# Cross-attention and a mixture of experts in one kernel: a reordered front, attention over nine units, contexts computed transposed

### What does this kernel compute?

```python
def attention(query, key, value):              # B=2, H=16, d=8, W=64
    q = rope(query @ q_w.T + q_b) * d ** -0.5
    k = rope(key @ k_w.T + k_b)
    v = value @ v_w.T + v_b
    # position p sees the keys p-64 .. p, and of those only the existing ones (0 .. 76)
    scores = where(mask, -inf, einsum("bhqd,bhqwd->bhqw", q, k_window))
    e = exp(scores - max(scores))
    probs = where(denom > 0, e / denom, 0)     # denom = sum of e
    return einsum("bhqw,bhqwd->bhqd", probs, v_window) @ o_w.T + o_b

def ffn(x):
    scores = softmax(x @ gate_w.T)
    combine = the two largest scores of a token, scaled to a sum of 2.5, else 0
    g = silu(x @ w_gate[e]) * (x @ w_up[e])    # for each expert e
    return sum_e combine[e] * (g @ w_down[e]) + silu(x @ sw_gate) * (x @ sw_up) @ sw_down

x = x + attention(layernorm(x), ctx, ctx)
x = x + ffn(layernorm(x))
```

### Which lines change?

Front. VectorE normalises tiles 3 to 6 before it takes the statistics of tiles 0 to 2, and GpSimd makes the low part of weight 0. TensorE runs 19 matmuls on a tile of zeros ahead of its first transposes and one more behind the keys; up 0 is interleaved with gate 0; the logits stand ahead of the transposes of tiles 0 to 2. ScalarE loads the table of Exp early. The value products move behind unit 1, and ScalarE instead of VectorE takes them from PSUM, without the bias. Gate 1 writes another bank.

Attention. Scores begin one unit later, two softmax steps go to each of the units 4 to 7, the exponentials to unit 8. A context now has the values as stationary and the turned probabilities as moving operand, so it comes out with features on the partitions: a near part is four matmuls of 32 output rows (four column groups of the array), and the denominators are as many matmuls again with a 0/1 matrix. VectorE divides, then adds the value bias as a scalar per partition; the transposes of the context and their copies are gone. The second group's transposes (`turn_x(1)`) stand behind up 13 instead of between gate 13 and up 13.

```diff
         def gate_bank(m):
+            if m == 1:
+                return att[1]
             if m == EXP_UNIT:
-                return value_ps
+                return att[1]
             return att[0] if m > NCH and (m - NCH) % 2 else gate_ps
...
 @block.vector
-            dve.wait_ge(ld_xa, 16)
-            norm_stats([0, 1, 2], NT)
             normalise([3, 4, 5, 6], 3)
-            dve.wait_ge(w_hi_ready, 1)
-            nc.vector.tensor_tensor(w_lo[:, 0, :], w[:, 0, :], w_hi[:, 0, :].bitcast(F32),
-                                    ALU.subtract).then_inc(w0_lo_ready, 1)
+            dve.wait_ge(ld_xa, 16)
+            norm_stats([0, 1, 2], NT)
+            xT_low(0)
             normalise([0, 1, 2], NT).then_inc(xn1_ready, 1)
-            xT_low(0)
+            route_shift(0)
             keys()
-            route_sub(0)
+            route_rank(0)
             route(0)
...
-                cv = ctx_ps[t][0:r, 0:H * (DH + 1)].rearrange("q (h d) -> q h d", h=H)
-                then(nc.vector.reciprocal(rden[0:r, t, :], cv[:, :, DH]))
-                nc.vector.tensor_tensor(cn[0:r, t, :].rearrange("q (h d) -> q h d", h=H), cv[:, :, 0:DH],
-                                        rden[0:r, t, :, None].to_broadcast([r, H, DH]), ALU.mult).then_inc(cn_ready, 1)
+                num, den = ctx_ps[t][:, 0:r], ctx_ps[t][:, DEN:DEN + r]
+                then(nc.vector.reciprocal(rden[:, t, 0:r], den))
+                then(nc.vector.tensor_tensor(shifted[:, t, 0:r], num, rden[:, t, 0:r], ALU.mult))
+                nc.vector.tensor_scalar(cT[:, t, 0:r], shifted[:, t, 0:r], aw["bias"][:, 5:6], None, ALU.add).then_inc(cT_ready, 1)
 @block.scalar
             deviation(3, 7, 1)
             weights_high(0)
+            xT_high(0)
             deviation(NT, NT + 3, 2)
-            xT_high(0)
+            act.wait_ge(sd_ready, 2)
+            nc.scalar.activation(sd[:, NT + 3:NT + 4], sd[:, NT:NT + 1], ACT.Exp)
             weights_high(1)
+            weights_high(2)
+            route_exp(0)
             act.wait_ge(xn1T_ps, 1)
             nc.scalar.copy(xn1T[:], down_ps[0][:, 0:NQ]).then_inc(xn1T_ready, 1)
-            weights_high(2)
-            route_exp(0)
+            weights_high(3)
...
+                if m == 5:
+                    values()
 @block.tensor
+            def keep_warm(n):
+                for _ in range(n):
+                    nc.tensor.matmul(att[2][:, :], idle[:, 0:P], idle[:], start=True, stop=True)
+
+            pe.wait_ge(idle_zeroed, 1)
+            keep_warm(N_WARM)
             pe.wait_ge(ld_c1, 16)
             turn_x(0)
...
                 elif part < 2:
-                    for j in range(4):
-                        n = 4 * part + j
-                        last = nc.tensor.matmul(ctx_ps[t][:, 2 * n * (DH + 1):2 * (n + 1) * (DH + 1)],
-                                                probT[:, p % 2, j * P:(j + 1) * P], vpair[:, t, n].rearrange("r e d -> r (e d)"),
-                                                start=(n == 0), stop=False, skip_group_check=True)
+                    shift = slice(16 - 16 * part, 48 - 16 * part)
+                    for a, b in (num, den):
+                        for c in range(4):
+                            values_ = cc["near1"][:, shift] if a else vpair[:, t, 4 * part + c, shift]
+                            last = nc.tensor.matmul(ctx_ps[t][32 * c:32 * c + 32, a:b], values_, probT[:, p % 2, c * P:(c + 1) * P],
+                                                    start=(part == 0 and a == 0), stop=False, skip_group_check=True)
                 else:
-                    for j in range(2):
-                        last = nc.tensor.matmul(ctx_ps[t][:, j * w_:(j + 1) * w_], probT[0:R2, p % 2, j * P:(j + 1) * P],
-                                                vbd2[:, t, j].rearrange("r h d -> r (h d)"), start=False, stop=True, skip_group_check=True)
+                    for a, b in (num, den):
+                        for j in range(2):
+                            shift = slice(16 - 16 * j, 144 - 16 * j)
+                            last = nc.tensor.matmul(ctx_ps[t][:, a:b], cc["far1"][0:R2, shift] if a else vbd2[:, t, j, shift],
+                                                    probT[0:R2, p % 2, j * P:(j + 1) * P], start=False, stop=(j == 1), skip_group_check=True)
...
-                    if i == 2 * NCH - 2:
-                        turn_x(1)
...
                 if m == NCH - 1:
+                    turn_x(1)
+                    down(NCH - 4)
                     turn_xr()
                     logits(1)
...
-EXP_UNIT = 7
+EXP_UNIT = 8
-SCORES_AT = [6, 9, 11, 12]
-SOFTMAX_AT = [6, 7, 8, 9, 9, 10, 11, 11, 12]
+SCORES_AT = [8, 11, 13, 15]
+SOFTMAX_AT = [8, 8, 10, 10, 12, 12, 14, 14, 16]
 ATTENTION = {i: [("scores", j)] for j, i in enumerate(SCORES_AT)} | {
-    15: [("turn_probs", 0), ("turn_probs", 1), ("down", EXP_UNIT - 4), ("context", 0), ("turn_probs", 2), ("context", 1)],
-    16: [("turn_probs", 3), ("context", 2)],
-    17: [("turn_probs", 4), ("context", 3), ("turn_ctx", 0)],
-    18: [("turn_probs", 5), ("context", 4), ("project", 0)],
-    19: [("context", 5)],
-    20: [("context", 6), ("turn_ctx", 1)],
-    21: [("project", 1)],
-    22: [("turn_ctx", 2)],
-    23: [("project", 2)],
+    19: [("turn_probs", 0), ("turn_probs", 1), ("down", EXP_UNIT - 3), ("context", 0), ("turn_probs", 2), ("context", 1)],
+    20: [("turn_probs", 3), ("context", 2)],
+    21: [("turn_probs", 4), ("context", 3), ("project", 0)],
+    22: [("turn_probs", 5), ("context", 4)],
+    23: [("context", 5), ("context", 6)],
+    24: [("project", 1), ("project", 2)],
 }
```

More of the change, by code:

```diff
@@ L76 @@
 ATT_ROWS = [128, 128, 64]
-NQ = sum(ATT_ROWS)
-QCOL = [0, 128, 256]
+NPOS = 160
+NQ = NB * NPOS
 KEY2 = 128 - WINDOW
@@ L96 @@
 C1, C1_W = columns(ident=P, half=8, eps=1, thr=E * E)
-C2, C2_W = columns(cosk=NB * S_CTX, sink=NB * S_CTX, m16=H, m4=4, m8=H2, valid=1, cosq=NQ, sinq=NQ)
-AW, AW_W = columns(ctxT=NB * S_CTX, kw=D, kws=D, vw=D, ctx2T=NB * R2, ctx1T=NB * P, bias=5, gw=E, qw=D, qws=D, ow=D)
+C2, C2_W = columns(cos=NPOS, sin=NPOS, m16=H, m4=4, near1=48, far1=144, valid=1)
+AW, AW_W = columns(ctxT=NB * S_CTX, kw=D, kws=D, bias=6, gw=E, vw=D, ctx2T=NB * R2, ctx1T=NB * P, qw=D, qws=D, ow=D)
+N_WARM, N_FILL = 19, 1
 AW_PARTS = [0, AW["vw"][0], AW["qw"][0], AW_W]
@@ L176, in build @@
         end_ps = [bank[3], bank[7]]
-        scores_ps = [*att, bank[4]]
+        scores_ps = [*att, down_ps[0], *att, bank[4], att[0]]
         route_ps = (att[2], att[1])
         pT_ps = [att[2], att[0]]
-        ctx_ps = [att[1], bank[4], att[1]]
-        TC, PC = 256, 384
+        ctx_ps = [bank[4], att[1], att[2]]
+        DEN, PC = 128, 384
         ld_xf, ld_xa, ld_x7 = sem("ld_xf"), sem("ld_xa"), sem("ld_x7")
@@ L365, in _ @@
             pool.wait_ge(ld_c1, 16)
-            pool.wait_ge(ld_values, 16)
+            pool.wait_ge(xn_ready, 4)
+            weights_low(0)
+            pool.wait_ge(ld_keys, 16)
             then(nc.gpsimd.tensor_copy(gw_hl[:, 0:E], aw["gw"]))
@@ L371, in _ @@
             block_keys()
+            weights_low(3)
             for m in range(2 * NCH):
-                for n in SPLIT_AT.get(m, []):
+                for n in LOW_SPLIT_AT.get(m, []):
                     weights_low(n)
@@ L376, in _ @@
                     block_last_keys()
-                if m == 6:
+                if m == 3:
+                    pool.wait_ge(ld_x7, 16)
+                    add_ob(7, 8)
+                if m == 8:
                     block_last_values()
-                if m == 8:
                     pool.wait_ge(xn1_ready, 1)
                     add_ob(0, 3)
-                if m == 1:
+                if m == EXP_UNIT + 1:
                     make_rstd(7, 8)
@@ L410, in xrT_copy, with values @@
                 nc.scalar.copy(xrT[:, 1, :], att[2][:, :]).then_inc(xrT_ready, 1)
+            def values():
+                act.wait_ge(v_ps, 1)
+                act.wait_ge(pair_blank, 2)
+                nc.scalar.copy(v2[:], value_ps[0:R2, NB * D:2 * NB * D].rearrange("k (b d) -> k b d", b=NB))
+                for e in range(2):
+                    rows_ = slice(KEY2 * e, KEY2 * e + KEY2)
+                    pairs = value_ps[rows_, 0:NB * D].rearrange("k (n e d) -> k n e d", e=2, d=DH)
+                    last = nc.scalar.copy(vpair[rows_, :, :, 16 + e * DH:16 + (e + 1) * DH].rearrange("k b j d -> k (b j) d"), pairs[:, :, e, :])
+                last.then_inc(v_ready, 1)
             def route_exp(g):
@@ L474, in _ @@
                         attend_exp(range(3))
-                    for step, n in ATTENTION.get(i, []):
-                        if step == "turn_ctx":
-                            ctxT_copy(n)
                 if m == NCH - 1:
                     xT_high(1)
-                for c in SPLIT_AT.get(m, []):
+                for c in HIGH_SPLIT_AT.get(m, []):
                     weights_high(c)
@@ L579, in route, with rope @@
```

(96 more changed lines are left out.)

115 lines of the change are left out of this document (54 added, 61 removed).

### Where does the old version spend its time?

The page is one execution under the profiler, slowest core; times in us unless marked ns, Lnnn a source line. Parts: engine busy times, 40 slices in busy tenths (PEclk is TensorE's granted clock), DMA queues, the critical chain, the costliest instruction groups (busy, mean ns, idle before and its releaser), DMA issues.

```text
span 98.1 us, 1427 instructions
## 1 busy us (share of the span) xinstructions
PE 83.3 (85%) x421; PEld 63.2 (64%) x421; DVE 79.1 (81%) x174; ACT 54.5 (56%) x105; POOL 58.1 (59%) x55
## 2 busy tenths in 40 slices
PE   0001999998589999989999999999999999999970
PEld 0001787754355577968877688877878787787860
DVE  1077958998999999396799899997785889998980
ACT  0604479896406399944625448698524557546700
POOL 0030555887970949393999985700027999499500
PEclk9999999999999999999999999999999999999999
DMA  2699896105991000000000000000499700000003
GB/s 48 198 366 406 325 414 259 40 7 168 423 330 51 0 0 3 0 0 0 0 7 0 0 3 0 0 0 7 66 362 374 251 25 0 0 0 0 0 0 107
DMA packets 4199, 10.40 MB, mean 106 GB/s; under 512 B 592, under 2 KB 2128, under 8 KB 3936
## 3 DMA queue, kind: packets, MB, share of 16 engines
q1 hardware_dynamic: 3328, 9.21, 26.6%
q10 hardware_dynamic: 864, 1.11, 3.3%
HBM read 9.76 MB, written 0.56 MB: 105 GB/s over the span
## 4 chain that ended last, share of the span: by engine, by line
PE 64%; ACT 14%; DVE 7%; DMA 6%; issue 4%; ACTq 1%; DVEq 0%
PE bank L852 12%; PE bank L813 11%; PE bank L814 10%; PE bank L815 10%; DMA xr<-x_tiles 6%; PE bank L859 6%; ACT L435 3%; ACT sg L435 2%; PE bank L957 2%; ACT near L426 2%; ACT w_hi L402 2%; PE bank L788 2%; ACT hid_hi L442 2%; DVE hid_lo L674 2%; PE bank L910 1%
## 5 line engine op out<-in xcount | busy, mean ns | idle before, releaser
L355 POOL TENSOR_TENSOR hid<-raw,spread 128x512 f32<-128x512 f32 x22 | 34.4, 1579 | 16.9 <-DMA spread<-comb_rows 10.0
L435 ACT ACTIVATE sg<-bank 128x512 f32<-128x512 f32 (+1 forms) x28 | 16.7, 598 | 24.3 <-PE bank L815 24.1
L674 DVE TENSOR_TENSOR hid_lo<-hid,hid_hi 128x512 fp32r<-128x512 f32 (+1 forms) x27 | 24.7, 919 | 1.7 <-ACT hid_hi L442 1.7
L813 PE MATMUL bank<-xT_hi,w_hi 128*128 128x512 f32 (+1 forms) x55 | 22.9, 416 | 0.6 <-DVE hid L667 0.4
L814 PE MATMUL bank<-xT_lo,w_hi 128*128 128x512 f32 (+1 forms) x55 | 21.8, 396 | 0.0
L815 PE MATMUL bank<-xT_hi,w_lo 128*128 128x512 f32 (+1 forms) x55 | 21.7, 395 | 0.0
L323 POOL TENSOR_TENSOR w_lo<-w,w_hi 128x384 fp32r<-128x384 f32 x13 | 14.2, 1101 | 7.0 <-ACT w_hi L402 7.0
L667 DVE TENSOR_TENSOR raw<-sg,bank 128x512 f32<-128x512 f32 x22 | 15.0, 681 | 4.1 <-ACT sg L435 2.6
L442 ACT CAST hid_hi<-hid 128x512 fp32r<-128x512 f32 (+1 forms) x27 | 16.5, 616 | 0.5 <-DVE hid L667 0.5
L813 PEld LDWEIGHTS bank<-xT_hi,w_hi 128*128 128x128 f32 (+1 forms) x55 | 10.3, 187 | 4.4 <-issue 1.5
L815 PEld LDWEIGHTS bank<-xT_hi,w_lo 128*128 128x128 f32 (+1 forms) x55 | 10.2, 186 | 2.6
(11 more groups left out here) (137 smaller groups left out, 124.1 us busy)
## 6 DMA issues: line engine op xcount, KB each, us to landing
spread<-comb_rows SPq DMA_DIRECT2D x2, 1024.0 KB, 8.7
w<-wall SPq DMA_DIRECT2D x2, 768.0 KB, 11.6
spread<-comb_rows SPq DMA_DIRECT2D x2, 768.0 KB, 5.2
spread<-comb_rows SPq DMA_DIRECT2D x4, 256.0 KB, 3.7
w<-wall SPq DMA_DIRECT2D x1, 576.0 KB, 10.3
c_sb<-c SPq DMA_DIRECT2D x1, 488.5 KB, 7.4
w<-wall SPq DMA_DIRECT2D x1, 384.0 KB, 8.5
outT<-xrT SPq DMA_DIRECT2D x3, 128.0 KB, 6.3
```

Of the source, the lines that this page charges most:

```text
L355: nc.gpsimd.tensor_tensor(hid[:, m % 4, :], raw[:, m % RAW, :], spread[:, min(c - NSH, E), :], ALU.mult).then_inc(scaled, 1)
L435: nc.scalar.activation(sg[0:wc, m % 3, :], gate_bank(m)[0:wc, :], ACT.Silu).then_inc(silu_done, 1)
L674: nc.vector.tensor_tensor(hid_lo[0:wc, m % 4, :], hid[0:wc, m % 4, :], hid_hi[0:wc, m % 4, :].bitcast(F32), ALU.subtract).then_inc(lo_done, 1)
L813: nc.tensor.matmul(dst, wh, xT_hi[:, g, :], start=True, stop=False)
```

### What were the times without the change?

| | |
|---|---|
| time, median of 3 runs | 99.77 us (99.47 to 99.84) |
| the profiled execution, its own time | 99.95 us |
| its span in the profile | 98.1 us |
| TensorE busy | 83.3 us (85%) |
| VectorE busy | 79.1 us (81%) |
| GpSimd busy | 58.1 us (59%) |
| ScalarE busy | 54.5 us (56%) |
| chain that ended last, by engine | PE 64%, ACT 14%, DVE 7%, DMA 6%, issue 4% |

### What was expected?

Bounds: transposes waiting for normalised rows in the front, TensorE and VectorE both nearly full in the scores stretch. Gains 1.8 + 0.3 + 0.9 + 0.6 - 0.7 = 2.9 us gave 96.9 us, range 94.6 to 99.3.

### Did it help?

The edit cost 13.9% of the run time.

The changed kernel takes 113.69 us (113.03 to 116.59), against 99.63 us: 1.139 times the time before, 95% interval 1.133 to 1.145. The run of 116.59 us had a lower mean clock than the other three (0.910 against 0.939), and the ratio leaves it out. The profiled execution took 113.66 us, its span is 111.9 us. TensorE is busy 95.2 us in place of 83.3, and the mean granted clock is 0.939 in place of 1.00.

A forecast was written before the change was run, and what follows sets the result against it.

The forecast's parts named there:

- The front: From the first transposes through gates 0 and 1: rest of gate 0 about 1.8 us sooner, gate 1 saves an estimated 0.3.
- The scores stretch: Where scores and softmax run: value additions leave VectorE, softmax steps are spread, VectorE stays the limit; 0.9 us saved, an estimate.
- The stretch behind: After the changed parts: full of matmuls, so it keeps its length and the gains ahead of it remain.
- The contexts: Near parts save 1.2 us by overlapping column groups, far ones return 1.0, three transposes go: together an estimated 0.6 saved.
- The turn of the groups: Second group's transposes come after up 13, so its logits wait for ScalarE and VectorE: an estimated 0.7 us lost.
- the way to a slower kernel that was named: In the contexts: column groups do not overlap, contexts add some 4 us, ending at 101.4 us; slower was given 0.13.

### Why was the prediction wrong?

The forecast was 96.9 us, a gain of 2.9; measured were 113.7, a loss of 14.1. **The main cause: at a few places TensorE had to wait for VectorE, 0.9 to 4.1 us at a time, and behind the longer waits its granted clock fell to half.** With the first cause of waiting undone (a PSUM bank that scores and down products shared) the kernel took 107.9 us, with the second eased (GpSimd holding up one VectorE subtraction, two of its operations moved away) 110.8, and with both and TensorE kept busy with dummy matmuls in a third wait, at the turn of the groups, 102.2 us. That is 11.5 of the 14.1 us.

- **The front: the rest of gate 0 comes 1.8 us sooner, gate 1 saves 0.3.** The rest of gate 0 came 1.4 us sooner (12.44 us instead of 13.82), and by the end of up 4 the lead was 2.1 us. The sum came out, partly by luck. The first transposes started 0.97 us sooner, not 1.2, and took 1.01 us, not the 0.60 that the dummy matmuls were to bring: VectorE normalises the four tiles between 7.99 and 9.10 us, and the transposes follow it. The dummies showed in the key products instead (0.43 us a row, 0.72 without them); without them gate 0's rest started at 13.15 us. And part of the lead is a wait of 0.41 us that went in the scores stretch, which is another term.

- **The scores stretch: VectorE stays the limit, and 0.9 us come back.** This step failed first, for 5.8 us. One line of the change, which the excerpt of the diff does not show, puts the fourth scores into the accumulator of the down products. So the first down product, which before had no such tie, stood behind the fourth softmax step, and gate 5 and up 5, next in TensorE's program, stood behind it. VectorE worked through the rest of four steps alone (4.12 of 4.28 us) and then had nothing to do until up 5 was done, 4.1 us later. Each engine waited for the other in turn. With the old bank the same softmax steps ran with no such wait, in a kernel of 107.9 us. Counted by the same matmuls, that kernel was 1.8 us ahead of the one before at the end of up 4 and, by an estimate, 3.5 us at the start of gate 8, so the forecast gain was there to be had. A busy share of 15.46 in 16.14 us says that an engine is full, not that it cannot be made to wait.

- **The stretch behind is full of matmuls and keeps its length.** It assumed a full clock all along, since the page before showed 9 in every slice. Behind the 4.11 us wait the granted clock was 0.55, and twice more about 0.5, the lower of the two levels (1.2 and 2.4 GHz), with a matmul of 512 columns every 0.43 us instead of 0.23. Filling the waits with matmuls on zeros, and nothing else, kept the clock at 1.00 in the profile and brought the kernel to 107.3 us: 6.4 us, nearly half the loss, was clock. The Trainium skill, "TensorE: Matmul & The Clock Gate", Part 1, says that the clock has two states and that activity decides which is granted; this trace agrees, with 0.50 in one stretch and 1.00 with the waits filled. That rule belonged among the rivals; the prediction used it only in the change's favour.

- **The contexts: column groups overlap and 0.6 us are saved; without overlap, 101.4 us.** They do overlap, as estimated. This is a near part, numerators and denominators, eight instructions each:

```profile
45.58 0.43 PE L962 MATMUL bank<-probT,vpair 128*32 128x128 f32 x8
45.82 0.40 PE L962 MATMUL bank<-probT,c_sb 128*32 128x128 f32 x8
46.15 0.43 PE L933 MATMUL bank<-c_sb,far 128*104 128x128 f32 x2
```

  From the first start to the last end it takes 0.64 us (0.66 forecast, 0.96 before), and 0.57 us to the next start, where it was 0.82 to 0.91. So the way to a slower kernel that was named did not happen: at full clock the four near parts save some 1.2 us. But the far parts give back more than the 1.0 us forecast. This is one before, up to the next start at 42.34, and one after, up to 50.19:

```profile
41.97 0.56 PE L962 MATMUL bank<-vbd,probT 104*128 104x72 f32 x4
```

```profile
49.37 0.61 PE L968 MATMUL bank<-probT,vbd 104*128 104x128 f32 x4
49.82 0.61 PE L968 MATMUL bank<-probT,c_sb 104*128 104x128 f32 x4
```

  That is 0.82 us instead of 0.37. The three of them took 1.1 us from start to next start and now take 3.0: 1.9 us more. With the context transposes that went (0.35 us) TensorE's part of the contexts comes out some 0.3 us longer, not 0.6 us shorter.

  The missed term was on VectorE: exchanged operands put the denominators of 128 tokens along the columns, eight copies of each, and a reciprocal took 0.94 us instead of 0.24, on the path from context to projection; the bias addition behind it is new there as well. With 16 columns inverted instead of all, 1.4 us came back (102.2 to 100.8), about half of it, by the rows, because that addition then no longer ran into a GpSimd product: more than the contexts were forecast to save.

- **The turn of the groups: the second group's transposes behind up 13 cost 0.7 us.** The waits there are 2.4 us for normalised rows (the 1.5 us ahead of the very first transposes is in that figure, so 0.95 at the turn) and 2.1 us for the low part, and 74.59 to 79.43 us ran at a clock of 0.50:

```profile
69.18 0.33 PE L785 MATMUL bank<-c_sb,xn 128*128 128x128 f32 x1 [0.95 <-DVE xn L539]
...
72.87 0.38 PE L798 MATMUL bank<-gw_hl,xT_hi 128*128 128x16 f32 x1 [2.15 <-DVE xT_lo L551]
```

```profile
70.69 1.52 DVE L674 TENSOR_TENSOR hid_lo<-hid,hid_hi 128x512 fp32r<-128x512 f32 x1 [0.37 <-ACT hid_hi L456]
```

  Waits of 3.1 us and, by an estimate from the matmuls' spacing, some 2.9 us of slow matmuls stand where 0.7 was forecast. On VectorE the low part, started at 72.13 us, stands behind the subtraction of the last row, which is for a down product and takes 1.52 us beside a GpSimd product. How much is the move itself and how much the attention that now ends a unit later was not separated.

- **Not foreseen: VectorE against GpSimd.** One subtraction took 3.90 us instead of 0.68 while GpSimd started three more operations without a pause. With two of GpSimd's operations moved to a time when it was idle, it took 1.40 us and the kernel 110.8 us, 2.9 less, about half of it because the clock no longer fell behind that wait. The Trainium skill, "SBUF — State Buffer", section "SBUF: two separate sides", says that GpSimd and a VectorE operation with two SBUF inputs share one port pair, as an exclusive lock. The trace agrees: the subtraction reads two SBUF tiles, while the products of the same time with one input in PSUM kept their 0.64 us each. But an addition with one SBUF input was held up as well in some runs (1.20 us instead of 0.29, beside a GpSimd product), so two inputs are not the only case.

With all this eased, the reciprocals too, the kernel still takes 100.8 us: 1.2 us over the time before, and the front's lead of 2.1 us is gone as well. That rest was not taken apart; by the trace, the wait ahead of the second group's logits, filled with dummy matmuls there, is about 2 us of it, and the wider far parts 1.9.

### What carries over to other kernels?

When a change moves a result to another PSUM bank, ask which later matmul of TensorE's program needs that bank free, what stands behind that matmul, and which engine frees it: here one bank cost 5.8 us. A wait of TensorE costs a second time where its clock falls behind it (6.4 of 14.1 us here), so put a price on a new wait of microseconds with the matmuls behind it at half speed, and try dummy matmuls in it to tell the two apart. And when operands are exchanged, cost what the new layout does to the small operations on the other engines: the matmuls of a near part gained some 0.3 us, those of a far part lost 0.4 or more, and a reciprocal lost 0.7.

### What did the runs show of the hardware?

- Behind TensorE's idle time of 4.11 us the granted clock was 0.55 over the next 3.73 us; with 17 matmuls on zeros in that wait it stayed 1.00. Behind two waits of 1.57 and 0.86 us it was 0.52 in the changed kernel, and 1.00 behind the same two (1.57 and 0.87) in the one with the old score bank.
- A VectorE subtraction of two SBUF tiles stayed open for 3.90 us, over the starts of three GpSimd operations (48.73, 49.69 and 50.94 us), so it did not get in between two of them that followed each other closely.
- Four matmuls of 32 output rows each, in four column groups, eight instructions of 128 columns, took 0.24 us up to the next start (45.58 to 45.82): together hardly longer than two instructions of 128 columns on the whole array, which took 0.22 us (16.00 to 16.22).
